# The output product of two attention layers, tile by tile

### What does this kernel compute?

```python
normed = _layernorm(hidden, g1, b1)
q, k, v = heads(normed @ Wq + bq), heads(normed @ Wk + bk), heads(normed @ Wv + bv)
weights = softmax(q @ k.T / sqrt(32) + (2 * adj - 1)) * (0.25 + 0.75 * adj)
weights = weights / maximum(weights.sum(-1), 1e-6)
hidden = hidden + (weights @ v) @ Wo + bo
h2 = _layernorm(hidden, g2, b2)
hidden = hidden + gelu(h2 @ Wf1 + bf1) @ Wf2 + bf2
```

```python
logits = q @ k.T / sqrt(32) + log(clip(adj, 1e-8, None))
return _layer_norm(x + (softmax(logits) @ v) @ Wo.T + bo, gamma, beta)
```

### Which lines change?

In the loop of layers 3 and 4 the output product of a pair of tiles was made for both tiles at step 16p + 28, a step with a burst of PV products. It is now made for one tile at step 16p + 29 and for the other at 16p + 32; (s - 11) % 8 is 2 and 5 there. The last pair's two products both stay at step 76. Each product has an entry of its own in the ring, of half a bank, and VectorE adds each in the step after.

```diff
-WEIGHTED_AT = [16 * pair + 28 for pair in range(PAIRS)]
+WEIGHTED_AT = [(16 * pair + 29, 16 * pair + 32) for pair in range(PAIRS - 1)] + [(16 * PAIRS + 12, 16 * PAIRS + 12)]
...
+def weighted(s):
+
+    return [(pair, n) for pair in range(PAIRS) for n in range(2) if WEIGHTED_AT[pair][n] == s]
...
-            if a and s in WEIGHTED_AT:
-                ring.add((a, "W", WEIGHTED_AT.index(s)), "dve")
+            for pair, n in weighted(s) if a else ():
+                ring.add((a, "W", pair, n), "dve")
...
-                    if a and s in WEIGHTED_AT:
-                        pair = WEIGHTED_AT.index(s)
-                        key = (a, "W", pair)
-                        if a == 1 and pair == 0:
+                    for pair, n in weighted(s) if a else ():
+                        key = (a, "W", pair, n)
+                        if a == 1 and (pair, n) == (0, 0):
                             pe.wait_ge(w_o_in, 16)
 
                         pe.wait_ge(a_o, a * GROUPS + 2 * pair + 2)
                         turn.wait_free(pe, key, turn_free)
-                        for n in range(2):
-                            for c in range(DC):
-                                last = pe.matmul(bank_tr[:, turn.bank(key), n * D:(n + 1) * D],
-                                                 o_T[:, c, n * P:(n + 1) * P], w_o[a][:, c, :],
-                                                 start=(c == 0), stop=(c == DC - 1))
+                        for c in range(DC):
+                            last = pe.matmul(bank_tr[:, turn.bank(key), 0:D], o_T[:, c, n * P:(n + 1) * P],
+                                             w_o[a][:, c, :], start=(c == 0), stop=(c == DC - 1))
                         last.then_inc(pe_turn, 1)
...
                 if group >= 2:
-                    dve.wait_ge(pe_turn, turn.filled((a, "W", group // 2 - 1)))
+                    dve.wait_ge(pe_turn, turn.filled((a, "W", group // 2 - 1, 1)))
...
-            def project_out(a, pair):
-
-
-                key = (a, "W", pair)
-                xs = x_sb[:, 2 * pair:2 * pair + 2, :]
-                if 0 < pair < PAIRS - 1:
+            def project_out(a, pair, n):
+
+
+                key = (a, "W", pair, n)
+                xs = x_sb[:, 2 * pair + n, :]
+                if 0 < pair < PAIRS - 1 and n == 0:
                     row_stats(range(2 * pair - 2, 2 * pair))
 
                 dve.wait_ge(p_x, PAIRS * (2 * a - 2) + pair + 1)
                 dve.wait_ge(pe_turn, turn.filled(key))
-                dve.tensor_tensor(xs, xs, bank_tr[:, turn.bank(key), :].rearrange("p (n d) -> p n d", n=2),
-                                  ALU.add).then_inc(turn_free["dve"], 1)
-                dve.wait_ge(turn_free["dve"], turn.nth[turn.index[key]])
-                dve.sem_inc(v_x, 1)
+                dve.tensor_tensor(xs, xs, bank_tr[:, turn.bank(key), 0:D], ALU.add).then_inc(turn_free["dve"], 1)
+                if n:
+                    dve.wait_ge(turn_free["dve"], turn.nth[turn.index[key]])
+                    dve.sem_inc(v_x, 1)
...
-                    if a and s - 1 in WEIGHTED_AT:
-                        project_out(a, WEIGHTED_AT.index(s - 1))
+                    for pair, n in weighted(s - 1) if a else ():
+                        project_out(a, pair, n)
```

### Where does the old version spend its time?

One profiled execution on the slowest core, in us unless ns is written; L12 is line 12 of the kernel. 1 busy time (PEld: TensorE's weight loads), 2 busy tenths in 40 slices (PEclk: granted clock), 3 DMA queues, 4 the chain that ended last, 5 costly groups with the idle time before them and its releaser, 6 DMA issues.

```text
span 566.3 us, 11675 instructions; the slowest of 8 cores (559.4 to 566.3 us)
## 1 busy us (share of the span) xinstructions
PE 515.9 (91%) x4378; PEld 348.9 (62%) x4378; DVE 468.8 (83%) x901; ACT 426.0 (75%) x733; POOL 318.1 (56%) x223
## 2 busy tenths in 40 slices
PE   6988989998998898989999999889998799999994
PEld 4454656565677685656667666645866566666662
DVE  4699979989759997798989999585248889899977
ACT  4479979997725546699999998585437999999970
POOL 1057879698964404988585814657033457574431
PEclk9999989999998999999999999999999899999998
DMA  8999786657613332966050424500039785644441
GB/s 226 215 186 167 147 121 112 153 98 179 118 56 139 114 110 51 125 101 135 2 113 38 76 77 56 142 10 2 1 56 141 120 152 89 134 75 65 77 68 74
DMA packets 102679, 58.31 MB, mean 103 GB/s; under 512 B 86624, under 2 KB 93536, under 8 KB 102496
## 3 DMA queue, kind: packets, MB, share of 16 engines
q1 hardware_dynamic: 102624, 57.58, 51.3%
HBM read 26.10 MB, written 1.05 MB: 48 GB/s over the span
## 4 chain that ended last, share of the span: by engine, by line
PE 50%; DVE 18%; POOL 9%; ACT 8%; DMA 6%; issue 6%; SPq 2%; POOLq 0%; DVEq 0%; ACTq 0%
PE bank_tr L926 15%; PE bank_sc L502 10%; PE bank_o L973 7%; PE bank_sc L917 7%; DVE probs L1346 6%; PE bank_o L933 4%; ACT probs L1220 3%; POOL w_o_both L791 3%; PE bank_sc L1103 2%; DVE pt L602 2%; DVE pt L1403 2%; PE bank_tr L1012 2%; POOL ring_adj L474 2%; DMA q_cat<-pt 2%; DMA pt<-in_x_cols 1%
## 5 line engine op out<-in xcount | busy, mean ns | idle before, releaser
L1220 ACT ACTIVATE probs<-probs,low_units 128x1024 f32<-128x1024 f32 x168 | 192.4, 1145 | 18.6 <-DVE low_units L1346 13.5
L1346 DVE CUSTOM_DVE_ANT_0 probs<-bank_sc,ring_adj 128x1024 f32<-128x1024 f32 x168 | 203.2, 1216 | 3.4 <-PE bank_sc L917 3.2
L926 PE MATMUL bank_tr<-ident,probs 128*128 128x128 f32 x1248 | 171.9, 279 | 15.2 <-ACT pt L1184 5.5
L926 PEld LDWEIGHTS bank_tr<-ident,probs 128*128 128x128 f32 x1248 | 142.0, 142 | 60.8 <-issue 21.0
L1403 DVE COPY pt<-bank_tr 128x512 f32<-128x512 f32 x152 | 104.5, 688 | 23.6 <-PE bank_tr L926 21.3
L917 PE MATMUL bank_sc<-k_cat,q_cat 96*128 96x512 f16 x384 | 112.6, 382 | 12.0 <-DVE low_units L1346 6.6
L1184 ACT ACTIVATE pt<-bank_tr 128x512 f32<-128x512 f32 x168 | 97.3, 586 | 18.6 <-PE bank_tr L926 17.7
L973 PE MATMUL bank_o<-pt,v_sb 128*32 128x256 f32 x1216 | 101.3, 387 | 0.0
L933 PE MATMUL bank_o<-pt,v_parts 128*32 128x256 f16 x480 | 65.5, 276 | 4.4 <-ACT pt L1184 1.7
L933 PEld LDWEIGHTS bank_o<-pt,v_parts 128*32 128x32 f16 x480 | 41.0, 96 | 35.3 <-issue 29.1
L917 PEld LDWEIGHTS bank_sc<-k_cat,q_cat 96*128 96x128 f16 x384 | 34.1, 98 | 32.3 <-DVE low_units L1346 12.0
(11 more groups left out here) (131 smaller groups left out, 831.2 us busy)
## 6 DMA issues: line engine op xcount, KB each, us to landing
ring_adj<-in_adj SPq DMA_DIRECT2D x32, 512.0 KB, 5.3
q_cat<-pt SPq DMA_DIRECT2D x36, 128.0 KB, 5.0
staged<-in_w_late SPq DMA_DIRECT2D x15, 256.0 KB, 4.2
k_cat<-pt SPq DMA_DIRECT2D x18, 128.0 KB, 3.7
k_cat<-pt SPq DMA_DIRECT2D x9, 256.0 KB, 7.1
x_sb<-in_x_rows SPq DMA_DIRECT2D x1, 1024.0 KB, 12.1
rows<-in_rows SPq DMA_DIRECT2D x1, 896.0 KB, 7.0
pt<-in_w_first SPq DMA_DIRECT2D x3, 256.0 KB, 5.9
```

The source lines that it names most:

```text
L926: last = pe.transpose(bank_tr[:, turn.bank((*key, i)), q * P:(q + 1) * P], src[:, (4 * i + q) * P:(4 * i + q + 1) * P], ident[:, :])
L1220: act.activation(probs_slot(a, s), probs_slot(a, s), ACT.Exp, scale=-1.0, bias=lift_slot(s) if by_dma(a, s) else low_slot(s), accum_out=su ...
L1346: dve.tensor_tensor_reduce(probs_slot(a, u), bank_sc[:, 2 * (u % 2):2 * (u % 2) + 2, :], ring_adj[:, tile % 4, :], -1.0, BIG, ALU.add, ALU ...
```

### How fast was the old version?

| What | Value |
| --- | --- |
| median of 3 runs (lowest to highest) | 610.77 us (567.79 to 734.95) |
| the profiled execution's own time | 568.15 us |
| its span, slowest core (all cores) | 566.3 us (559.4 to 566.3) |
| TensorE matmul busy | 515.9 us (91%) |
| VectorE busy | 468.8 us (83%) |
| ScalarE busy | 426.0 us (75%) |
| GpSimd busy | 318.1 us (56%) |
| mean granted clock of the cores | 0.985 to 0.994 |
| chain that ended last, share of TensorE | 50% |
| chain that ended last, share of VectorE | 18% |

### Did it help?

The edit hardly moved the run time (+0.44%).

The change makes the kernel slower by a little: 570.05 us (median of 16 runs) against 568.25 us (median of 16 runs of the kernel before). The ratio is 1.0044, with a 95% interval of 1.0031 to 1.0058, which is 2.5 us (1.8 to 3.3 us). A few executions of either kernel, at 610 us and more, were disturbed and are not in the ratio.

The account below looks back on a forecast made before the run. The prediction took TensorE to bound the attention of layers 3 and 4. Its terms, -2.2 - 0.6 + 0.6 = -2.2 us, led from 568 us to 566 us, with a range of 560 to 571 us.

Parts of the forecast that it names:

- TensorE bounds the stretch and loses no matmul: In 120 us of layer 4's attention TensorE was taken as the limit; its output products stay at 7.9 us.
- the pauses of VectorE (1.09 us) and ScalarE (0.70 us) behind the long piece: Pauses ahead of the residual add and ScalarE's copy mostly go, saving 1.1 us in each of layers 3 and 4.
- The 0.6 us ahead of the output products: TensorE's idle time there in layer 4; with 1.6 us for VectorE it capped the gain at 2.2 us per layer.
- the prediction's sum: Over layers 3 and 4: 2.2 us off, 0.6 us off and 0.6 us added, together -2.2 us.
- the first half's add would overlap the second product: At the end of each of layers 3 and 4, claimed to save 0.3 us each, 0.6 us in all.
- VectorE's longer adds cost 0.158 us a pair: Two 128x256 adds replace one 128x512: 158 ns more per pair, 1.3 us over 8 pairs, half of it felt.
- The other side named: VectorE's longer adds and products delay the scores some 0.5 us per half; 16 halves make 8 us, time 576 us.

### Why was the prediction wrong?

The prediction said 566 us, 2.2 us less than before; the kernel took 570.05 us, 2.5 us more than before by the ratio (1.0044, 1.0031 to 1.0058). Its range, 560 to 571 us, and "within 2%" held, its sign did not.

**The main cause.** TensorE is the engine that bounds the attention of layers 3 and 4, and the moved output product makes it wait for ScalarE, 0.39 us six times. The transposed reciprocals (R) lie in one of the three PSUM banks of the ring, and each new entry of the ring waits until the entry three before it is emptied. ScalarE copies R out only behind an exponential, some 1.6 us after R is filled. Before the change the product of both tiles, 1.8 us of TensorE, ran right behind R and covered that time. After it, the first tile's product is the third entry behind R and needs R's bank; from the scores' start to the product's start TensorE takes 0.98 us where it takes 0.44 us without the wait, so each wait delays it by 0.54 us, of which the profile records 0.39 us as idle. A pair of tiles costs 0.58 us more (31.74 against 31.17 us between the bias steps of units 28 and 44 of layer 3, on every core).

The runs that changed one thing each bear this out. The product moved by one step in one piece, with nothing split, cost the same 0.58 us a pair and a ratio of 1.0045. The split alone, at the old step, cost 0.11 us a pair; its ratio of 1.0022 (1.0005 to 1.0040) also holds the 0.35 us of layer 4 told below. The change with R copied ahead of the exponential cost 0.15 us a pair; its ratio of 1.0032 (1.0014 to 1.0050) does not tell it from the change by whole times. And that earlier copy in the kernel before gave nothing (ratio 0.9992). With the two halves at the still later steps 16p + 32 and 16p + 34, the next transposes became the third entry behind R and waited the 0.39 us in the product's place.

The kernel before has this wait too, where a reader of its trace could have found it. At the first R of each layer (step 12) no output product follows, and the transposes that come third behind R wait the same 0.39 us (layer 4, core 6; in layer 3 it is 0.38 us at 258.39):

```profile
452.71 0.44 PE L999 MATMUL bank_tr<-ident,staged 128*128 128x128 f32 x2
...
453.21 1.15 ACT L1220 ACTIVATE spare<-spare,low_units 128x1024 f32<-128x1024 f32 x1
...
454.34 0.38 ACT L1203 ACTIVATE o_turned<-bank_tr 128x256 f32<-128x256 f32 x1
...
454.86 1.06 PE L926 MATMUL bank_tr<-ident,probs 128*128 128x128 f32 x8 [0.39 <-ACT o_turned L1203]
```

At the steps 20, 36 and 52, where ScalarE copies one half of the probabilities ahead of its exponential and not two, R is empty 0.9 to 1.2 us after it is filled, and the trace records no wait of TensorE for it.

In the Trainium skill the page Perfetto Trace Analysis (Optimization Strategy) says that the same gap repeating on the engine that should be saturated can mean that there isn't enough PSUM for the next tile. The trace agrees as far as the symptom goes, six gaps of 0.39 us before a PSUM bank came free; but the number of banks was three before as well, and it was the order of the fillings and of ScalarE's program that opened the gap.

**That TensorE bounds the stretch and loses no matmul:** right, and what TensorE waited for in the kernel before lay elsewhere, so there was little to win.

**That the pauses of VectorE (1.09 us) and ScalarE (0.70 us) behind the long piece would give back 1.1 us a layer:** this is the step that failed. The pauses shrank (VectorE's to 0.16 us) and nothing came back, since in the kernel before TensorE went from group to group without a pause for the 15 us from that step's scores on (layer 3, core 6). The idle time that the prediction hoped to shorten was not behind the product at all. The waits for VectorE ahead of the scores stayed as they were: seven of 0.18 to 0.33 us from unit 12 of layer 4 on, 1.4 us in all on core 6, before and after. The 0.6 us ahead of the output products is the last pair's, whose step did not move (0.55 us before and after). What the prediction's sum lacked is a term for a new wait, 0.58 us for each of four pairs: it asked only who waits for the piece, not what the piece was hiding. It also put the piece right behind the burst of PV products, where the transposes of R lie between the two.

**That at the end of each layer the first half's add would overlap the second product, 0.3 us:** wrong. In layer 4 VectorE was still scaling the other tiles when both products were ready, and did the two adds in a row, 0.74 us against 0.68 us. In layer 3 instructions of the feed-forward block stood ahead of the two adds, which came in a row as well, 1.4 us after the products.

**That VectorE's longer adds cost 0.158 us a pair, half of it felt:** the size was near (2 x 409 - 684 = 134 ns), the effect was none that the traces show: with the split alone, at the old step, the transposes behind the products started 0.09 us later than in the kernel before, and they started behind ScalarE's copy of R, not behind an add.

**The other side named:** VectorE delaying the scores, 8 us. The direction happened, by another engine and a third of the size.

**The sum.** Two pairs of a layer pay 0.58 us each. The third pays nearly nothing (22.45 against 22.40 us from the bias step of unit 60 to the last add of layer 3): in the kernel before, TensorE ran out of scores a few steps later and waited for ScalarE there, and the second half's product now stands in that gap. The row is of the kernel before, layer 3:

```profile
357.08 0.66 PE L926 MATMUL bank_tr<-ident,probs 128*128 128x128 f32 x4 [0.38 <-ACT pt L1184]
```

From the first bias step to the last add layer 3 grew from 136.20 to 137.43 us (mean of the cores), 1.23 us. Layer 4 grew from 130.75 to 132.31 us, 1.56 us: twice 0.58 us, 0.05 us at the third pair, and 0.35 us at one place (below). Together 2.8 us, against 2.5 us (1.8 to 3.3 us) by the ratio.

### What carries over to other kernels?

Before work is moved out of a crowded step, ask what it covers there: in a ring of a few banks, follow the order of the fillings and see which bank the work after the gap will ask for, and where in its reader's program that bank is emptied. A pause of an engine that is not the limit is worth nothing by itself; look for the pause on the limiting engine in that very step, not in an average over 120 us. And where a wait appears, moving the reader ahead of its long neighbour left less of it here (0.15 us of 0.58) than moving the work again (0.32 and 0.43 us), as long as the next wait behind it is looked at too; neither reached the kernel that left the work where it was. A wait of this kind may already stand in the trace of the kernel before, at a place that lacks the covering work, and its length there is a first size for the term that the sum needs (0.39 us, where a pair came to lose 0.58 us).

### What did the runs show of the hardware that was not expected?

In all four kernels with the product split, whatever its steps, layer 4 loses 0.35 us at one place, unit 20, at least eight steps ahead of the first product; in the three kernels without the split it doesn't (28.85 or 28.86 against 29.20 to 29.22 us between the bias steps of units 12 and 28, on all cores). After the change, core 6:

```profile
463.39 0.15 DVE L1353 TENSOR_SCALAR low_units<-low_units 128x1 f32<-128x1 f32 x1
...
463.82 0.69 DVE L1405 COPY pt<-bank_tr 128x512 f32<-128x512 f32 x1 [0.28 <-issue]
464.43 1.22 DVE L1348 CUSTOM_DVE_ANT_0 probs<-bank_sc,ring_adj 128x1024 f32<-128x1024 f32 x1
464.56 0.66 PE L931 MATMUL bank_tr<-ident,probs 128*128 128x128 f32 x4 [0.16 <-DVE pt L1405]
```

VectorE stands still for 0.28 us ahead of a copy whose source has long been filled; the profile knows no releaser ("issue"), and TensorE then waits for the bank. The split kernels have 24 instructions more than the others (11699 against 11675; 16 of them are VectorE's), so that many later ones stand elsewhere in their programs. That this is the reason was not tried and stays open; the 0.35 us is an eighth of the 2.8 us.

How exactly such a loop repeats was not expected either: between units 28 and 44 all 8 cores agree within 0.02 us, while whole executions of one kernel scatter by some 3 us. A cost of 0.1 us a pair can be read from one trace of each kernel.
